# Folds and turns in two row tiles of TensorE, and one fold that sums the Chebyshev polynomial, in a four-layer graph network

## What was changed

Each fold, and each turn of x, becomes eight small matmuls: for each of four row tiles of nodes and each of the two graphs, 64 rows (the features of one graph) by 128 columns (nodes) are loaded as the stationary operand, and 64 columns of the weight (or of the identity) are the moving one. The two graphs lie on the two halves of the rows and write to two different banks of PSUM. Transposes of MEAN 3 to 7, CHEB0, CHEB1 and x are done in the same way, as float32 matmuls with the identity; MEAN 0 to 2 keep the transpose. `mix`, the stacks, the copy of the mixed sum and its turn go: the transposed rows of x, CHEB0, CHEB1 are kept, and one fold for CHEB2 sums four terms with the weights `w_power`, in which the residual and b2 are folded. VectorE then normalises CHEB2 straight from PSUM, so its scaling by d and its addition of the residual go. `y` and `square` have three tiles instead of two, CONV is normalised into z, the weights other than the first are loaded later by SyncE and prepared in later sections, and the order of the sections changes so that at most five terms follow one another.

```diff
-    ([(CHEB1, 2), (CHEB2, 0), (CHEB1, 3)], [[(CHEB1, 2), (CHEB1, 3), (CHEB2, 0)]]),
-    ([(CHEB2, 1), (CHEB2, 2)], [[(CHEB2, 1), (CHEB2, 2)]]),
-    ([(CHEB2, 3), (CONV, 0)], [[(CONV, 0), (CHEB2, 3)]]),
...
+    ([(CHEB1, 2), (CHEB2, 0)], [(CHEB1, 2), (CHEB2, 0)], [((CHEB1, 2),), ((CHEB2, 0),)]),
+    ([(CHEB1, 3), (CHEB2, 1)], [(CHEB1, 3), (CHEB2, 1)], [((CHEB1, 3),), ((CHEB2, 1),)]),
+    ([(CONV, 0), (CHEB2, 2)], [(CONV, 0), (CHEB2, 2)], [((CONV, 0),), ((CHEB2, 2),)]),
+    ([(MEAN, 4), (CHEB2, 3)], [(MEAN, 4), (CHEB2, 3)], [((MEAN, 4),), ((CHEB2, 3),)]),
...
+        def banks_of(use):
+
+            unit = unit_of(use)
+            both = two_banks[(len(SINGLES) // 2 + UNITS.index(unit)) % PAIRS_OF_BANKS]
+            own = slice(unit.index(use) * nodes // 2, (unit.index(use) + 1) * nodes // 2)
+            return both[:, :].rearrange("p (b c) -> p b c", b=2)[:, :, own]
...
                 for t in range(tiles):
-                    last = nc.tensor.transpose(bank_of(use)[:, t * P:(t + 1) * P],
-                                               x_over_d[q % SLOTS][:, 2 * t:2 * t + 2, :], ident[:, :])
+                    for h in range(2):
+                        half = graph_rows(h)
+                        last = nc.tensor.matmul(banks_of(use)[:, h, t * feat:(t + 1) * feat],
+                                                x_over_d[q % SLOTS][half, 2 * t:2 * t + 2, :], ident[half, half],
+                                                start=True, stop=True)
                 last.then_inc(bank_filled, 1)
 
-            def fold(s, q, narrow=False):
-                if s == CHEB0:
-                    turn_x(q)
+            def fold_term(use, rows_t, weight, row_tiles, first, final):
+
+                for t in row_tiles:
+                    for g in range(2):
+                        last = nc.tensor.matmul(
+                            banks_of(use)[:, g, t * feat:(t + 1) * feat],
+                            rows_t[graph_rows(g), t * P:(t + 1) * P], weight(graph_rows(g)),
+                            start=first and t == row_tiles[0], stop=final and t == row_tiles[-1],
+                            skip_group_check=True)
+                return last
+
+            def fold(s, q):
+                use = (s, q)
+                all_tiles = range(tiles)
                 if s == CHEB2:
-                    pe.wait_ge(sum_copied, q + 1)
-                    use = ("sum", q)
+
+                    wait_banks(pe, use)
+                    pe.wait_ge(x_copied, X_USES.index(("x", q)) + 1)
+                    pe.wait_ge(powers_weighed, 5)
+                    for k, rows_t in enumerate((x_t[q % SLOTS], rows_t_of(CHEB0, q), rows_t_of(CHEB1, q))):
+                        fold_term(use, rows_t, lambda own: w_power[own, k, :], all_tiles, k == 0, False)
+                    pe.wait_ge(pt_copied, product_count(s, q))
+                    last = fold_term(use, rows_t_of(s, q), lambda own: w_power[own, 3, :], all_tiles, False, True)
                 else:
...
+                    if s == LINEAR:
+                        pe.wait_ge(w1_centred, 1)
+                        last = fold_term(use, rows_t_of(s, q), lambda own: w1_sb[own, :], all_tiles, True, True)
+                    elif s == CONV:
+                        pe.wait_ge(weights_centred, 5)
+                        last = fold_term(use, rows_t_of(s, q), lambda own: w3_sb[own, :], all_tiles, True, True)
+                    else:
+                        last = fold_term(use, rows_t_of(s, q), lambda own: ident[own, own], all_tiles, True, True)
                 last.then_inc(bank_filled, 1)
...
             def normalise(s, q):
                 k = q % SLOTS
                 dve.wait_ge(rstd_done, norm_count(s, q))
+                if s == CHEB2:
+                    nc.vector.tensor_tensor(graphs_of(xf[k]), graphs_in((s, q)), by_graph(rstd, q), ALU.mult)\
+                        .then_inc(norm_done, 1)
+                    return
```

More of the change, by code:

```diff
@@ L13 @@
 A_BUFS = 3
-LAST_SLOTS = 3
 RING = 6
+PAIRS_OF_BANKS = RING // 2
 ROWS_T = 3
+Y_BUFS = 3
 MEAN, LINEAR, CHEB0, CHEB1, CHEB2, CONV = range(6)
-STAGES = (MEAN, LINEAR, CHEB0, CHEB1, CHEB2, CONV)
 NORMS = (MEAN, LINEAR, CHEB2, CONV)
@@ L34 @@
[L34 to L45, removed]
+    ([(LINEAR, 0), (MEAN, 3)], [(LINEAR, 0), (MEAN, 3)], [((LINEAR, 0), (MEAN, 3))]),
+    ([(LINEAR, 1), (LINEAR, 2)], [(LINEAR, 1), (LINEAR, 2)], [((LINEAR, 1), (LINEAR, 2))]),
+    ([(CHEB0, 0), (LINEAR, 3)], [(CHEB0, 0), ("x", 0), (LINEAR, 3)], [((CHEB0, 0), (LINEAR, 3)), (("x", 0),)]),
@@ new lines @@
+    ([(CHEB0, 4), (CHEB0, 5)], [(CHEB0, 4), ("x", 4), ("x", 5), (CHEB0, 5)],
+     [((CHEB0, 4), (CHEB0, 5)), (("x", 4), ("x", 5))]),
+    ([(CHEB0, 6), (CHEB0, 7), (CHEB1, 4)], [(CHEB0, 6), (CHEB0, 7), ("x", 6), ("x", 7), (CHEB1, 4)],
+     [((CHEB0, 6), (CHEB0, 7)), (("x", 6), ("x", 7)), ((CHEB1, 4),)]),
+    ([(CHEB1, 5), (CHEB2, 4)], [(CHEB1, 5), (CHEB2, 4)], [((CHEB1, 5),), ((CHEB2, 4),)]),
+    ([(CHEB1, 6), (CHEB2, 5)], [(CHEB1, 6), (CHEB2, 5)], [((CHEB1, 6),), ((CHEB2, 5),)]),
+    ([(CHEB1, 7), (CHEB2, 6)], [(CHEB1, 7), (CHEB2, 6)], [((CHEB1, 7),), ((CHEB2, 6),)]),
@@ L46 @@
+    ([(CONV, 4), (CHEB2, 7)], [(CONV, 4), (CHEB2, 7)], [((CONV, 4),), ((CHEB2, 7),)]),
+    ([(CONV, 5), (CONV, 6)], [(CONV, 5), (CONV, 6)], [((CONV, 5), (CONV, 6))]),
 ]
 LAST = (CONV, 7)
[L48 to L55, removed]
+PRODUCTS = FIRST + [step for products, _, _ in SECTIONS for step in products] + [LAST]
@@ L56, with folds_of @@
+def folds_of(uses):
+    return [use for use in uses if use[0] != "x"]
+FOLDED = FIRST + [step for _, uses, _ in SECTIONS for step in folds_of(uses)] + [LAST]
 NORM_STEPS = [step for step in FOLDED if step[0] in NORMS]
-PART_STEPS = [step for step in FOLDED if step[0] in (MEAN, CHEB2)]
-BIAS_STEPS = [step for step in FOLDED if step[0] in (LINEAR, CHEB2)]
+Y_STEPS = [step for step in NORM_STEPS if step[0] != CHEB2]
 POWER_STEPS = [step for step in FOLDED if step[0] in (CHEB0, CHEB1)]
 LINEAR_STEPS = [step for step in FOLDED if step[0] == LINEAR]
-COPIED_STEPS = [step for step in PRODUCTS if step[0] != CHEB2]
@@ L64 @@
[L64 to L68, removed]
+CHEB2_STEPS = [step for step in FOLDED if step[0] == CHEB2]
+X_USES = [use for _, uses, _ in SECTIONS for use in uses if use[0] == "x"]
+PASSING = [step for step in PRODUCTS if step[0] not in (CHEB0, CHEB1)]
@@ L74 @@
 IN_HALVES = 48
-JOBS_IN = [0, 1, 3, 5, 8, 7, 0, 2, 3, 3] + [0] * 10
+JOBS_IN = [0, 1, 3, 5, 8, 5, 2, 2, 2, 2, 2] + [0] * 10
 JOBS = [list(range(FIRST_LATER + sum(JOBS_IN[:k]), FIRST_LATER + sum(JOBS_IN[:k + 1]))) for k in range(len(SECTIONS))]
 CENTRE_IN = {4: 4, 5: 5, 6: 6, 7: 7}
[L80 to L96, removed]
+SINGLES = [("job", job) for job in range(8)]
+for q, use in enumerate(FIRST):
+    SINGLES += [("job", job) for job in range(8 * q + 8, 8 * q + 11)]
+    SINGLES += [("w1", 0)] if q == 1 else []
+    SINGLES += [use] + [("job", job) for job in range(8 * q + 11, min(8 * q + 16, EARLY))]
+HALVES = [("half", 0), ("half", 1)]
+USES = SINGLES + [use for _, uses, _ in SECTIONS for use in uses] + HALVES
+UNITS = [unit for _, _, units in SECTIONS for unit in units] + [(half,) for half in HALVES]
 def resnorm_kernel(nc, x, adj, w1, w2, b2, w3, b3, out):
@@ L142, in resnorm_kernel @@
         z = [sb(f"z{k}", [P, rows, feat]) for k in range(SLOTS)]
-        residual_of = {LINEAR: xf, CHEB2: xf, CONV: z}
-        y = [sb(f"y{k}", [P, rows, feat]) for k in range(2)]
-        square = [sb(f"square{k}", [P, rows, feat + 1]) for k in range(2)]
+        residual_of = {LINEAR: xf, CONV: z}
+        y = [sb(f"y{k}", [P, rows, feat]) for k in range(Y_BUFS)]
+        square = [sb(f"square{k}", [P, rows, feat + 1]) for k in range(Y_BUFS)]
         pt_sb = [sb(f"pt_sb{k}", [P, nodes]) for k in range(ROWS_T)]
-        first_two = [[sb(f"first_two{k}_{g}", [P, nodes]) for g in range(2)] for k in range(SLOTS)]
-        last_two = [[sb(f"last_two{k}_{g}", [P, nodes]) for g in range(2)] for k in range(LAST_SLOTS)]
+        x_t = [sb(f"x_t{k}", [P, nodes]) for k in range(SLOTS)]
+        power_t = {s: [sb(f"power_t{s}_{k}", [P, nodes]) for k in range(SLOTS)] for s in (CHEB0, CHEB1)}
         cols = pairs * rows
@@ L172, in resnorm_kernel @@
         b3_sb = sb("b3_sb", [P, 1, feat])
[L173 to L181, removed]
+        w_power = sb("w_power", [P, 4, feat])
+        w_sum = sb("w_sum", [P, 12])
+        w_tmp = power_t[CHEB1][SLOTS - 1][:, :].rearrange("p (k f) -> p k f", f=feat)
+        w2_sb = power_t[CHEB1][SLOTS - 2][:, 0:4 * feat].rearrange("p (k f) -> p k f", f=feat)
+        w2_last = power_t[CHEB1][SLOTS - 2][:, 4 * feat:8 * feat].rearrange("p (k f) -> p k f", f=feat)
+        w1_rows = power_t[CHEB0][SLOTS - 1][0:feat, 0:wide]
+        ident_f = sb("ident_f", [P, feat])
+        b2_masked = sb("b2_masked", [P, feat])
+        pt = [ctx.enter_context(nc.psum_tensor(f"pt{k}", [P, nodes], F32)) for k in range(2)]
```

(224 more changed lines are left out.)

372 lines of the change are left out of this document (154 added, 218 removed).

## The program it belongs to

```python
x = _layernorm(x + (adj / clip(sum(adj, 2), 1)) @ x)                     # MEAN
x = _layernorm(x + einsum('bnf,of->bno', adj @ x, W1))                   # LINEAR
# CHEB0, CHEB1, CHEB2: d = sum(adj, 2) ** -0.5, L = I - d adj d
# P0 = I, P1 = L, P2 = 2 L P1 - P0, P3 = 2 L P2 - P1
x = _layernorm(x + sum_k((P_k @ x) @ W2[k]) + b2)
x = _layernorm(x + adj @ (x @ W3) + b3)                                  # CONV
```

## Baseline

| what | value |
|---|---|
| median of three runs | 246.98 us (246.64 to 247.52) |
| profiled execution, own time | 247.28 us |
| its span in the profile | 245.5 us |
| PE (TensorE matmuls) busy | 236.3 us, 96% of the span |
| PEld (TensorE weight loads) busy | 109.3 us, 45% |
| VectorE (DVE) busy | 146.0 us, 59% |
| ScalarE (ACT) busy | 101.4 us, 41% |
| GpSimd (POOL) busy | 108.4 us, 44% |
| mean granted TensorE clock | 0.998 of full speed |

### One profiled run, no edit

How to read it: one execution, slowest core, us unless ns; L and a number is a source line. 1 busy time by engine, 2 the same in 40 slices (tenths; PEclk the granted TensorE clock), 3 DMA queues, 4 the chain that set the end, 5 groups by cost and what they waited for, 6 DMA issues and landing times.

```text
span 245.5 us, 3636 instructions
## 1 busy us (share of the span) xinstructions
PE 236.3 (96%) x1331; PEld 109.3 (45%) x1331; DVE 146.0 (59%) x263; ACT 101.4 (41%) x176; POOL 108.4 (44%) x98
## 2 busy tenths in 40 slices
PE   7999999999999999999999999999999999999990
PEld 7674554355343534334344344444534334334370
DVE  0475985887690845886797886667411105175564
ACT  2553525231691923733322221322593735542241
POOL 1425184599740000418528438699600002245653
PEclk9999999999999999999999999999999999999999
DMA  7999999600047588570011011000000000000004
GB/s 258 394 330 326 245 211 215 121 0 0 3 104 144 140 193 192 110 152 0 0 47 43 0 43 40 6 0 0 3 0 1 3 0 0 0 3 0 21 24 130
DMA packets 38882, 21.48 MB, mean 88 GB/s; under 512 B 18512, under 2 KB 37008, under 8 KB 38864
## 3 DMA queue, kind: packets, MB, share of 16 engines
q1 hardware_dynamic: 37776, 20.59, 33.4%
q0 software_dynamic: 256, 0.26, 0.7%
q10 hardware_dynamic: 832, 0.39, 0.6%
HBM read 19.14 MB, written 2.10 MB: 86 GB/s over the span
## 4 chain that ended last, share of the span: by engine, by line
PE 90%; DMA 6%; ACT 1%; SPq 1%; POOL 1%; DVE 0%; POOLq 0%; issue 0%
PE pt L543 66%; DMA a_rows<-in_adj_dram 6%; PE ring L550 5%; PE ring L564 3%; PE ring L606 3%; PE ring L602 3%; PE ring L498 3%; PE ring L559 3%; PE ring L574 2%; PE pt L640 1%; PE ring L510 1%; POOL rstd L1089 1%; ACT pt_sb L710 0%; POOLq L124 0%; SPq L441 0%; SPq L429 0%
## 5 line engine op out<-in xcount | busy, mean ns | idle before, releaser
L1035 POOL TENSOR_TENSOR rstd<-var_eps,minus_half 128x8 f32<-128x8 f32 x31 | 50.5, 1642 | 116.2 <-DVE var_eps L873 116.2
L543 PE MATMUL pt<-at,z 128*64 128x512 f32 x384 | 84.9, 595 | 0.0
L543 PE MATMUL pt<-at,xf 128*64 128x512 f32 x240 | 53.9, 595 | 0.0
L543 PEld LDWEIGHTS pt<-at,z 128*64 128x64 f32 x384 | 26.9, 137 | 49.8 <-issue 49.7
L688 ACT ACTIVATE pt_sb<-pt 128x512 f32<-128x512 f32 x39 | 23.2, 596 | 61.8 <-PE pt L543 61.4
L881 DVE TENSOR_TENSOR xf<-y,rstd 128x512 f32<-128x512 f32 x31 | 26.0, 838 | 26.9 <-POOL rstd L1035 26.9
L714 ACT ACTIVATE square<-y 128x512 f32<-128x512 f32 x31 | 19.5, 633 | 45.1 <-DVE y L868 33.9
L891 DVE TENSOR_TENSOR z<-ring,inv_sum 128x512 f32<-128x512 f32 x16 | 10.4, 683 | 34.4 <-PE ring L550 34.4
L543 PEld LDWEIGHTS pt<-at,xf 128*64 128x64 f32 x240 | 16.8, 137 | 30.5 <-issue 30.3
L543 PE MATMUL pt<-at,centred 128*64 128x512 f32 x128 | 29.0, 595 | 0.0
L825 DVE STREAM_TRANSPOSE at<-a_rows 128x512 f32<-128x512 f32 x36 | 23.0, 686 | 2.8 <-DMA a_rows<-in_adj_dram 2.8
(11 more groups left out here) (83 smaller groups left out, 222.2 us busy)
## 6 DMA issues: line engine op xcount, KB each, us to landing
a_rows<-in_adj_dram SPq DMA_DIRECT2D x5, 1024.0 KB, 9.2
a_rows<-in_adj_dram SPq DMA_DIRECT2D x20, 256.0 KB, 6.5
a_rows<-in_adj_dram SPq DMA_DIRECT2D x32, 128.0 KB, 3.4
a_rows<-in_adj_dram SPq DMA_DIRECT2D x4, 512.0 KB, 4.7
centred<-in_x_dram SPq DMA_DIRECT2D x11, 128.0 KB, 4.4
out_dram<-xf SPq DMA_DIRECT2D x7, 128.0 KB, 1.9
centred<-in_x_dram SPq DMA_DIRECT2D x20, 32.0 KB, 3.3
out_dram<-xf SPq DMA_DIRECT2D x20, 32.0 KB, 1.7
```

The lines of the kernel that those rows point to most:

```text
L543: last = nc.tensor.matmul(pt[n % 2][g * feat:(g + 1) * feat, :], source[:, g * tiles + c, :], at[q % AT_SLOTS][:, g, c, :], start=(c == 0) ...
L1035: nc.gpsimd.tensor_tensor(cols_of(rstd, q), cols_of(var_eps, q), minus_half[:, :], ALU.pow)\
```

## Timing with the edit

The kernel now needs 13.6% more time.

| | before | after |
|---|---|---|
| median | 246.88 us (246.64 to 247.52) | 280.27 us (280.11 to 282.03) |
| span of the profiled execution | 245.5 us | 278.4 us |
| PE busy | 236.3 us | 264.1 us |
| DVE, ACT, POOL busy | 146.0, 101.4, 108.4 us | 134.4, 64.6, 97.6 us |

The ratio is 1.136, with a 95% interval of 1.131 to 1.142: slower by 33.4 us.

What follows compares the result with a forecast made beforehand. TensorE was taken to bound the kernel: 45 us of its folds, turns and mixes go, 77 terms at 0.50 us (38.5 us) come, 6.5 us less. That gave 240.0 us, between 231.0 and 264.0 us.

Steps and rivals of the forecast that it cites:

- TensorE bounds the kernel, and what is taken from the other engines gives nothing by itself: Whole kernel: matmuls are 90% of the chain that ended last; work taken from VectorE, ScalarE and GpSimd is off that path.
- Two row tiles run side by side: In each new fold or turn: two row tiles work at once, assumed for 0.45 us a term, 34 us in all.
- The time of a term goes with its moving columns: In the 77 new terms: 64 moving columns set 0.45 us a term, 0.50 us with some loss, 38.5 us in all.
- The 45 us that go: TensorE work removed: 37 turns (16 us), 8 mixes (14 us), 8 wide folds (8 us), narrow folds worth 7.5 (7 us).
- No new wait: Between a fold and the product needing its norm: another pair's product still stands there, so no new wait was counted.
- The rival named, that loading 128 columns sets the pace: In the new terms: 0.88 us a term, 68 us in all, kernel about 270 us; slower had a chance of 0.34.

## Afterwards

### Why the prediction was wrong

The main cause of the 33 us is that a fold or turn in two row tiles, called a term here, takes 0.895 us. Each of its 16 records loads 128 columns as the stationary operand to move only 64, and the load sets the pace. The 77 terms take about 69 us where the work that they replace took 45, so they would have had to stay below 0.58 us each; this is some 24 us of the 33, and a new wait of TensorE with a lower clock behind it is the other 8. With 32 moving columns instead of 64 in the polynomial's fold, four terms took 3.64 us instead of 3.67; with 96 and 64 loaded columns instead of 128, a term took 0.68 and 0.47 us instead of 0.895.

- **TensorE bounds the kernel, and what is taken from the other engines gives nothing by itself: right.** ScalarE's busy time fell from 101.4 to 64.6 us, VectorE's from 146.0 to 134.4, GpSimd's from 108.4 to 97.6, and matmuls remain 90% of the chain that ended last. VectorE matters at one place only, in the new wait below.
- **Two row tiles run side by side: right.** With both matmuls of a pair put on the same 64 rows, a term took 1.79 us instead of 0.895, at a granted clock of 1.00. The Trainium skill, "TensorEngine Tiling (Array Packing)", section Tiling Modes, has it that different tiles can load weights and multiply in parallel. By that, the trace agrees: 0.895 against 1.79 us.
- **The time of a term goes with its moving columns, 0.45 us, with some loss 0.50: wrong, and this is the step that failed.** The price was taken from the narrow fold of the kernel before, where a pair moves 128 columns over 64 loaded ones in 0.11 us; halving the moving columns was taken to halve the time. The change also doubles the loaded columns, and a pair stays at 0.112 us. The 77 terms were taken as 38.5 us; at 0.895 us each they are 69 us. The Trainium skill, "TensorE: Matmul & The Clock Gate", section LDWEIGHTS (loading the stationary operand), gives the time of a load as its columns divided by 1.2, in nanoseconds, whatever the number of rows: 107, 80 and 53 ns for 128, 96 and 64 columns, as estimates from that page. By that, the runs agree: a pair took 112, 85 and 59 ns.
- **The 45 us that go: about right, and they show where the rest went.** A turn was one transpose record a tile, 0.43 us for four; as float32 matmuls with the identity it takes 0.895 us, so 29 turns cost 29 x 0.465 = 13.5 us more. With the turns as transposes in the same row tiles the kernel took 264.76 us instead of 280.27. The polynomial's mix and turn took 1.72 + 0.43 us; four terms take 3.58, so eight of them cost 11.4 us more. Folds with a weight, 0.90 to 1.0 us before, are about even. The narrow folds that go were counted as worth 7.5; the trace has 112 + 16 records of them, which are eight, and the sum stays at 45 us.
- **No new wait: wrong, by 8 us.** It was said only of the norms, and they do fit. But the change also moves VectorE's last turns of the adjacency matrix into the section right before the product that needs them, one between and one behind the steps of two norms. TensorE stood still twice there, 5.3 us in all, its granted clock was 0.50 to 0.78 in the stretches behind, and two products took 15.2 us instead of 7.0. With these turns one section earlier both took 3.5 us again and the kernel 273.65 us instead of 280.27.
- **The rival named, that loading 128 columns sets the pace, came true in its mechanism:** 0.88 us a term and 68 us in all, against 0.895 measured and the 69 that follow from it. Its total, 270 us, lacked the 8 us of the wait. The range ended at 264 us, below the price of this rival, though slower had a chance of 0.34.

The sum: 13.5 us for the turns, 11.4 for the polynomial and 8.2 for the wait and its clock are 33.1 us, and the folds with a weight change this by less than 1 us; the spans differ by 32.9 us.

### What to carry to other kernels

Price a small matmul by the larger of its load (stationary columns) and its move (moving columns), and count the records: a float32 matmul with the identity is not a transpose, here 0.895 us against 0.25 to 0.30 us for the same turn in the same tiles. Halving the moving columns gains nothing where it doubles the loaded ones: the narrow fold before, with 64 loaded and 128 moving columns, and the fold in row tiles, with 128 loaded and 64 moving ones, both take 0.112 us a pair, and only 64 with 64 took 0.059 us. When an order of work changes, look at every producer of the next operand, also at preparation that was never late before: two turns of the adjacency matrix, of 0.70 us each and placed among two norms, cost 8 us here with the lower clock that followed.

### What the runs showed of the hardware that was not expected

- A turn by transpose in row tiles took 0.06 to 0.075 us a pair of 128 loaded and 64 moving columns, a pair of records of the float32 matmul of the same size 0.112 us. Why a pair of transposes is shorter was not tried. The Trainium skill, "TensorE: Matmul & The Clock Gate", section LDWEIGHTS (loading the stationary operand), would give 107 ns for a load of 128 columns, an estimate by its formula. The transposes do not agree with it, and the measurement decides.
- The granted clock fell without TensorE being idle. With 64 moving columns in the polynomial's folds it stayed at 1.00 through such a stretch and the product behind it; with 32 moving columns it went to 0.50, that is from 2.4 to 1.2 GHz, in products behind several of the folds, and the kernel took 289.4 us instead of 280.27 for half of the moving work in these folds. With both graphs on one row tile the clock fell within the folds, and the mean granted clock of the run was 0.868, against 0.981 in the changed kernel, at the same number and size of matmuls.
